# Opening by pairs of batches, the fifth norm and the router's logits inside the cross attention, and expert tiles in straight code

### Which function is being tuned?

```python
# x: (16, 112, 256) tokens; ctx: (16, 375, 256)
# layer 0
q, k, v = x @ Wq + bq, x @ Wk + bk, x @ Wv + bv
x = LN(x + softmax(exp(-(q_sq + k_sq - 2 q k^T))) @ v @ Wo + bo)        # first half of the opening
sim = sigmoid(beta + alpha * ctx @ x^T)                                 # (16, 375, 112)
mask = one_hot(argmax(sim, axis=over the 375 clusters))
agg = (sim * mask) @ x + ctx
x = LN(x + x + (agg / (mask.sum(-1) + 1)) gathered back by sim)         # second half of the opening
x = LN(x + ffn(x))                                                      # hidden width 1024
# layer 1
x = LN(x + attn(x))                                                     # 16 heads, angles from a table
x = LN(x + cross_attention(x, ctx))                                     # 8 heads of 64: "fifth norm"
g = x @ gate_w + gate_b                                                 # the router's logits, 16 experts
y = sum over the best 2 experts of p_e * expert_e(x)                    # silu(x w1 + b1) * (x w3 + b3) @ w2
out = LN(x + y + shared_expert(x))                                      # two shared blocks of width 352
```

### What does the change do?

1. Opening: queries and keys are projected for two batches at a time (224 columns), keys in even iterations and queries in odd ones. The squares are summed over the two halves of the features by GpSimd, so that a batch's distances take four matmuls and not six. The tanh is taken of the similarities with tokens on the partitions, which the argmax needs anyway, and its result is turned by three transposes; the second similarity product, with clusters on the partitions, is gone. Several buffers move into the arena, which grows.
2. The stage of the fifth norm is gone. In the cross attention, the norm of a group of four batches, its transposes (units "L") and its logits (units "G") are inserted in the ring's order some batches later; the last group's follow at the end. The shared expert's weights are loaded during the cross attention.
3. The expert tiles are straight code for 43 tiles, with one expert lookup a tile on TensorE, four x buffers, three bias and three output buffers; SyncE issues loads and stores.

```diff
 # opening, TensorE
-                def project_qk(b):
+                def project_pair(p, w, at, done):
...
-                    for g, w in ((0, wq), (2, wk)):
-                        for m in range(C):
-                            for c in range(C):
-                                mm = nc.tensor.matmul(qk_ps[:, (g + m) * T:(g + m + 1) * T], w[:, c, m * P:(m + 1) * P],
-                                                      k.x_feat[:, c, b * T:(b + 1) * T], start=(c == 0), stop=(c == C - 1))
+                    for m in range(C):
+                        for c in range(C):
+                            mm = nc.tensor.matmul(qk_ps[:, m * 2 * T:(m + 1) * 2 * T], w[:, c, m * P:(m + 1) * P],
+                                                  k.x_feat[:, c, p * 2 * T:(p + 1) * 2 * T], start=(c == 0), stop=(c == C - 1))
...
                 def distances(b):
...
-                    for c in range(C):
-                        nc.tensor.matmul(out, k.ones[:, 0:T], k2[:, lane, c, :], start=False, stop=False)
-                    for c in range(C):
-                        mm = nc.tensor.matmul(out, q2[:, lane, c, :], k.ones[:, 0:T], start=False, stop=(c == C - 1))
+                    pe.wait_ge(square_sums, (p + 1) * 2)
+                    nc.tensor.matmul(out, k.ones[:, 0:T], k2s[:, lane, cols], start=False, stop=False)
+                    mm = nc.tensor.matmul(out, q2s[:, lane, cols], k.ones[:, 0:T], start=False, stop=True)
...
+                def turn_tanh(b):
+                    pe.wait_ge(tanhed, b + 1)
                     if b:
-                        pe.wait_ge(tanhed, b)
+                        pe.wait_ge(sig_ready, b)
                     for j in range(KC):
-                        for c in range(C):
-                            mm = nc.tensor.matmul(simT_ps[0:KT, j * T:(j + 1) * T],
-                                                  ctx_feat[:, lane, c, j * KT:(j + 1) * KT], k.x_feat[:, c, b * T:(b + 1) * T],
-                                                  start=(c == 0), stop=(c == C - 1))
+                        mm = nc.tensor.transpose(thT_ps[0:KT, j * T:(j + 1) * T], th[:, b % 4, j * KT:(j + 1) * KT], k.ident[0:T, 0:T])
 # opening, GpSimd, in add_squares
+                    nc.gpsimd.tensor_tensor(out[:, p % 2, :], src[:, p % 2, 0, :], src[:, p % 2, 1, :], ALU.add).then_inc(square_sums, 1)
 # opening, ScalarE
                 def tanh(b):
-                    act.wait_ge(sims, b + 1)
                     if b >= 4:
-                        act.wait_ge(sig_ready, b - 3)
-                    nc.scalar.activation(th[:, b % 4, :, :], simT_ps[0:KT, 0:KC * T].rearrange("p (j t) -> p j t", j=KC),
-                                         ACT.Tanh, scale=ab[0:KT, 1, 0:1], bias=ab[0:KT, 1, 1:2]).then_inc(tanhed, 1)
+                        act.wait_ge(th_turned, b - 3)
+                    nc.scalar.activation(th[:, b % 4, :], low[:, b % 2, :], ACT.Tanh, scale=-0.5,
+                                         bias=ab[0:T, 1, 1:2]).then_inc(tanhed, 1)
 # order of the cross attention's units
+def last_norm_units(b):
+    units = []
+    if b >= 2 * GB - 1 and b % GB == GB - 1 and b < NB:
+        units += [(("L", half), b // GB - 1) for half in range(2)]
+    if b >= 2 * GB and b % GB == 0:
+        units += [("G", b // GB - 2)]
+    if b == NB + 1:
+        units += [(("L", half), G - 1) for half in range(2)] + [("G", G - 1)]
+    return units
 # cross attention, TensorE
+                def gate_logits(n):
+                    at = cross_bank("G", n)
+                    pe.wait_ge(gate_loaded, 32)
+                    pe.wait_ge(e_emptied, kept_by_act[e_unit[("L", 1), n]])
+                    for i in range(GB):
+                        out, b = ring[0:T, at, i * E:(i + 1) * E], n * GB + i
+                        for c in range(C):
+                            nc.tensor.matmul(out, k.x_feat[:, c, b * T:(b + 1) * T], gate_w[:, c, :], start=(c == 0), stop=False)
+                        mm = nc.tensor.matmul(out, k.ones[0:1, 0:T], gate_b[:, :], start=False, stop=True)
 # cross attention, ScalarE and VectorE, beside the batches
+                    if b > GB and b % GB == 1:
+                        root_last(b // GB - 1)
...
+                    if b > GB and b % GB == 1:
+                        centre_last(b // GB - 1)
+                    if b > GB and b % GB == 2:
+                        normalise_last(b // GB - 1)
+                centre_last(G - 1)
+                normalise_last(G - 1)
 # cross attention, SyncE
+                sp.wait_ge(joined, 2 * G)
+                load_shared_weights(k, sp, own_loaded)
+                sp.wait_ge(own_loaded, 16 * 7)
 # decoder
-            phase_layernorm(k, "ln4_", transpose=True, last=False)
 # expert tiles
-TILES += TILES % 2
...
-                def project(j, lane):
+                def project(j):
+                    e = expert[j % 4] = pe.value_load(tile_expert[0:1, j:j + 1], min_val=0, max_val=E - 1)
                     pe.wait_ge(x_kept, j + 1)
...
-                    e = pe.value_load(tile_expert[0:1, bass.ds(j, 1)], min_val=0, max_val=E - 1)
...
-                def project_out(j, lane):
+                def project_out(j):
...
-                    e = pe.value_load(tile_expert[0:1, bass.ds(j, 1)], min_val=0, max_val=E - 1)
+                    e = expert[j % 4]
...
-                pipelined(pe, TILES, 4, body)
+                for i in range(1, TILES + 4):
+                    if i - 1 < TILES:
+                        turn_x(i - 1)
+                    if 0 <= i - 4 < TILES:
+                        turn_a(i - 4)
+                    if 0 <= i - 2 < TILES:
+                        project(i - 2)
+                    if 0 <= i - 4 < TILES:
+                        project_out(i - 4)
```

More of the change, by code:

```diff
@@ L276, in load_cross_weights, with shared_weights, load_shared_weights @@
     sp.dma_start(affine, k.dram["L1_xattn_affine"]).then_inc(loaded, 16)
+def shared_weights(k):
+    own = k.arena[:, (E - 2) * WEXP:E * WEXP].rearrange("p (e n) -> p e n", e=2)
+    return (own[:, :, 0:2 * C * INTER].rearrange("p e (w n) -> p e w n", w=2 * C),
+            own[:, :, 2 * C * INTER:WEXP].rearrange("p e (c n) -> p e c n", c=3))
+def load_shared_weights(k, sp, loaded):
+    w13, w2 = shared_weights(k)
+    for e in range(2):
+        sp.dma_start(w13[:, e, :, :], k.dram["ffn_w13"][E + e].rearrange("w (c p) n -> p (w c) n", p=P)).then_inc(loaded, 16)
+        sp.dma_start(w2[:, e, 0:2, :], k.dram["ffn_w2"][E + e, 0:2 * P].rearrange("(c p) n -> p c n", p=P)).then_inc(loaded, 16)
+        sp.dma_start(w2[0:INTER - 2 * P, e, 2, :], k.dram["ffn_w2"][E + e, 2 * P:INTER]).then_inc(loaded, 16)
+    sp.dma_start(k.sb13[:, :, :, :], k.dram["ffn_sb13"]).then_inc(loaded, 16)
 RING = FFN_RING
@@ L301, in ring_units @@
             order += [(("V", 3), b + LK - 1)]
+        order += last_norm_units(b)
+    order += last_norm_units(NB + 1)
     unit, kept_by_act, kept = {}, [], 0
@@ L382, in phase_kernel_and_cluster_attention, with queries_at, keys_at @@
         SEL, AVG = 6, 3
+        PAIRS = NB // 2
+        def queries_at(i):
+            return [0] if i == 0 else [(i + 1) // 2] if i % 2 and i < NB - 1 else []
+        def keys_at(i):
+            return [i // 2] if i % 2 == 0 and i < NB else []
         def norms(i):
@@ L431, in _, with add_squares @@
                                allow_small_or_imprecise_dtypes=True).then_inc(rank_made, 1)
+                def add_squares(p, n):
+                    src, out = ((q2, q2s), (k2, k2s))[n]
+                    pool.wait_ge(squared, p * 2 + n + 1)
+                    if p >= 2:
+                        pool.wait_ge(dist, 2 * (p - 1))
+                    nc.gpsimd.tensor_tensor(out[:, p % 2, :], src[:, p % 2, 0, :], src[:, p % 2, 1, :], ALU.add).then_inc(square_sums, 1)
+                for p in range(PAIRS):
+                    add_squares(p, 0)
+                    add_squares(p, 1)
             @block.tensor
@@ L631, in sigmoid @@
                         half = den[:, b % 2, 1, j:j + 1]
-                        one = nc.scalar.activation(sig[:, b % 2, j, :], th[:, b % 4, j, :], ACT.Identity, scale=half, bias=half)
+                        one = nc.scalar.activation(sig[:, b % 2, j, :], thT_ps[0:KT, j * T:(j + 1) * T], ACT.Identity, scale=half, bias=half)
                     one.then_inc(sig_ready, 1)
@@ L653, in _ @@
                         softmax(i - 2)
-                    if i < NB:
-                        squares(i)
+                    for p in queries_at(i):
+                        squares(p, 0)
+                    for p in keys_at(i):
+                        squares(p, 1)
                     if 0 <= i - 9 < NB:
@@ L797, in _ @@
                         average(i - 9)
-                    if i < NB:
-                        take_qk(i)
+                    for p in queries_at(i):
+                        take_pair(p, 0)
+                    for p in keys_at(i):
+                        take_pair(p, 1)
```

(126 more changed lines are left out.)

366 lines of the change are left out of this document (139 added, 227 removed).

### What did one profiled run look like?

One profiled execution on the slowest core, in us unless ns is written; L12 is line 12 of the kernel. 1 busy time (PEld: TensorE's weight loads), 2 busy tenths in 40 slices (PEclk: granted clock), 3 DMA queues, 4 the chain that ended last, 5 costly groups with the idle time before them and its releaser, 6 DMA issues. The chain is left out here.

```text
span 1845.3 us, 23736 instructions
## 1 busy us (share of the span) xinstructions
PE 1642.2 (89%) x8075; PEld 997.3 (54%) x8076; DVE 795.5 (43%) x1843; ACT 704.5 (38%) x1417; POOL 101.0 (5%) x150
## 2 busy tenths in 40 slices
PE   6877879999999999998889999999977998899960
PEld 5755645565555555555445455555545554566640
DVE  3566744147338239246344343333351421333336
ACT  1434431127436436535644545544442110222220
POOL 0000000000100100100100000000000240000015
PEclk9899889999999999999989999999995999999985
DMA  9311201400000000100000000000005621344323
GB/s 283 135 53 60 84 26 68 175 1 1 1 0 1 1 0 1 63 1 17 17 10 13 13 9 18 9 18 1 1 1 184 214 82 48 102 133 129 127 91 107
DMA packets 57694, 106.11 MB, mean 58 GB/s; under 512 B 6074, under 2 KB 36493, under 8 KB 57598
## 3 DMA queue, kind: packets, MB, share of 16 engines
q1 hardware_dynamic: 35518, 70.09, 11.5%
q10 hardware_dynamic: 19008, 27.40, 4.8%
q0 software_dynamic: 3072, 7.34, 1.3%
HBM read 87.77 MB, written 17.04 MB: 57 GB/s over the span
## 5 line engine op out<-in xcount | busy, mean ns | idle before, releaser
L986 PE MATMUL c_ring<-arena 128*128 128x448 f32 x1024 | 391.8, 541 | 3.4 <-DVE arena L1495 3.4
L986 PEld LDWEIGHTS c_ring<-arena 128*128 128x128 f32 x1024 | 192.1, 190 | 186.5 <-issue 179.0
L1757 DVE TENSOR_REDUCE arena<-d_sc_ps 112x2 f32<-112x974 f32 x64 | 75.0, 1172 | 191.2 <-PE d_sc_ps L1130 191.2
L1092 PE MATMUL c_ring<-arena 128*122 128x512 f32 x256 | 123.8, 611 | 5.0 <-ACT arena L1366 5.0
L1076 PE MATMUL c_ring<-arena 128*128 128x487 f32 x256 | 119.1, 594 | 1.7 <-ACT arena L1343 1.7
L1279 ACT ACTIVATE arena<-c_ring,ffn_scale 128x448 f32<-128x448 f32 x64 | 40.2, 633 | 205.4 <-PE c_ring L986 205.3
L972 PE MATMUL c_ring<-x_feat,arena 128*128 128x448 f32 x256 | 100.8, 553 | 0.7 <-PEq L396 0.7
L1393 ACT ACTIVATE arena<-d_sc_ps,arena 112x487 f32<-112x487 f32 x128 | 84.6, 671 | 3.4 <-DVE arena L1757 3.4
L2272 PE MATMUL t_y_ps<-f_weights,t_aT 128*128 (+1 forms) x264 | 67.0, 389 | 12.9 <-issue 10.1
L2343 DVE TENSOR_TENSOR x_feat<-t_gate_ps,t_b 128x352 f32<-128x352 f32 x44 | 23.1, 525 | 125.7 <-PE t_up_ps L2255 78.7
L1142 PEld LDWEIGHTS d_sc_ps<-ident,arena 112*122 112x122 f32 x512 | 50.5, 141 | 47.7 <-issue 47.4
(11 more groups left out here) (325 smaller groups left out, 2683.2 us busy)
## 6 DMA issues: line engine op xcount, KB each, us to landing
t_b<-in_ffn_b ACTq DMA_DIRECT2D x44, 352.0 KB, 3.5
f_weights<-in_ffn_w SPq DMA_DIRECT2D x18, 704.0 KB, 8.0
arena<-in_ctx_tok SPq DMA_DIRECT2D x32, 375.0 KB
arena<-in_ctx_feat SPq DMA_DIRECT2D x16, 375.0 KB, 3.1
d_qk<-in_ctx_tok SPq DMA_DIRECT2D x16, 375.0 KB
sorted_x<-d_qk SPq DMA_DIRECT2D x11, 512.0 KB, 6.1
t_x<-sorted_x ACTq DMA_DIRECT2D x44, 128.0 KB, 3.0
sorted_y<-t_ys ACTq DMA_DIRECT2D x44, 128.0 KB, 3.3
```

The lines of the kernel that those rows point to most:

```text
L986: mm = nc.tensor.matmul(ring[:, at, 0:GN], weight[:, c, o * P:(o + 1) * P], src[:, c, :], start=(c == 0), stop=(c == HC - 1))
L1092: mm = nc.tensor.matmul(ring[0:JT, at, :], kvin[:, lane, c, j * JT:(j + 1) * JT], wkv[:, c, INNER:2 * INNER], start=(c == 0), stop=(c == C ...
L1757: nc.vector.tensor_reduce(mx[:, lane, 2 * p:2 * p + 2], sim_ps[0:T, :, 0:NJ], AX.X, ALU.max, negate=True).then_inc(e_maxed, 1)
```

### How fast was the old version?

| | us |
|---|---|
| median of 3 runs | 1845.13 (1841.63 to 1848.57) |
| the profiled execution's own time | 1847.09 |
| span of the profile | 1845.3 |
| TensorE (PE) busy | 1642.2 (89%) |
| TensorE weight loads (PEld) busy | 997.3 (54%) |
| VectorE (DVE) busy | 795.5 (43%) |
| ScalarE (ACT) busy | 704.5 (38%) |
| GpSimd (POOL) busy | 101.0 (5%) |
| mean granted TensorE clock | 0.947 |

### What was predicted before the run?

TensorE was taken to set the order of all three changed regions. Opening 24, boundary net 12 and tiles 13 us sum to 49 us, giving 1796 us, range 1772 to 1822.

### Did it help?

The edit saved 3.9% of the run time.

| | before | after |
|---|---|---|
| median, us | 1846.85 (1841.63 to 1849.7, 4 runs) | 1775.58 (1771.41 to 1776.88, 4 runs) |
| span of the profile, us | 1845.3 | 1772.9 |
| TensorE busy, us | 1642.2 (89%) | 1591.4 (90%) |
| mean granted clock | 0.947 | 0.950 |

The ratio is 0.9613, with a 95% interval of 0.9585 to 0.9642. So the kernel became 71 us faster, where 49 us were forecast; 1775.58 us lies inside the stated range, near its lower end.

What follows compares the result with a forecast made beforehand.

Steps and rivals of the forecast that it cites:

- Opening: Opening: pairwise projections, fewer distance matmuls and transposes for the second similarity product remove 41 us; 24 us counted as gain.
- The discount: Opening: 24 of 41 us counted, as TensorE idles a quarter on VectorE and ScalarE chains and GpSimd joins one.
- Boundary: Last cross matmuls to shared expert, 50.6 us: 24 us less, but 12 us more inside cross attention; net 12 us.
- Tiles: Expert tiles: one tile fewer, straight code and half the expert lookups together win 13 us.
- 6% of it is idle: Expert tiles: at 4.75 us a tile, TensorE is idle 6% of the time, some 13 us.
- two thirds: Expert tiles: straight code with half the expert lookups wins two thirds of some 13 us idle.
- The 44th tile: Expert tiles: one tile of 44 goes, saving 4.7 us.
- The strongest way to a slower end: Chains pace the opening, inserted norms hold cross attention's ring of banks 35 us beyond other gains: about 1855 us; slower 0.03.

Runs made afterwards that it cites:

- all that is old but the loop: Changed kernel, straight code, but 44 tiles, two lookups behind waits, ScalarE issuing with two buffers, one signal for both projections: 1812.42 us, ratio 0.9798.

### Why was the prediction right in its direction and too small?

The change is faster mainly because the expert tiles lost 37.8 us of the stage's 222.7 us; the opening gave 19.7 us by its one trace, and moving the fifth norm and the logits 13.9 us net. With the old tile stage alone put back the kernel took 1815.2 us, against 1775.6 us with all of the change: 39.6 of the 71 us. The other 32 us are the opening and the boundary together; no run puts the boundary back alone, so its share rests on the two traces.

**Opening: 24 us were forecast, as the part of 41 us of removed TensorE work that would show.** The trace has 19.7 us. The work removed was over-estimated: a batch's projections fell from 2.2 to 1.7 us (1.5 forecast), the sums of squares from 1.2 to 0.8 us (0.6 us less forecast), the second similarity product from 1.8 to 0.5 us, as forecast. That is 2.2 us a batch and 35 us in 16, not 41. The discount was the right kind of step, and of about the right size (19.7 of 35 us showed, 24 of 41 were forecast): TensorE was busy 29.6 of 40 us between 60 and 100 us before and 28.9 after, so the chains through VectorE and ScalarE still leave their gaps. With the second product alone put back the kernel took 1787.9 us, 12.3 us more, for 21 us of TensorE work. What the pairs and GpSimd's sums gave is then about 7 to 10 us of the 19.7, by difference and not by a run; the two were not tried apart. Profiles of six kernels with this same opening have it end between 232.1 and 239.2 us, so one profile gives this stretch only to some 4 us.

**Boundary: 24 us off it and 12 us on top of the cross attention were forecast.** Measured 25.4 and 11.5. From the end of the last cross output to the last logits it took 13.4 us, where 13 were forecast, and the change of stages 9.9, where 10 were. Of the 25.4 us, 1.9 us are a wait for the router's weights that the sum did not have and that is gone too. The inserted work shows in the cross attention of the kernel after at its full price, since TensorE paces that stage (it is busy 100.0 of 100 us between 1200 and 1300 us); busy time between 240 and 1368 us:

```profile
L1184 PE MATMUL c_ring<-e_gate_w,x_feat 128*112 128x16 f32 x32 | 4.3, 249 | 0.0
...
L1185 PE MATMUL c_ring<-e_gate_b,ones 1*112 1x16 f32 x16 | 2.9, 254 | 0.0
L1173 PE MATMUL c_ring<-ident,x_tok 112*128 112x112 f32 x24 | 2.8, 261 | 0.0
```

These are 10.0 us, against the 11.5. The logits of a batch took 1.34 us from start to start at the boundary before, at a granted clock of 0.50 (1.2 GHz), the lower of the two levels, with TensorE idle for 11.8 us right before them; inside the cross attention, at 1.00, they take 0.79 us from start to start (eight batches there; the third group's logits lie behind the last cross output, in the wait for the last norm). ScalarE's square roots need four loads of its function table, 1.28 us each. The three inside the cross attention held up little: TensorE's waits for ScalarE ahead of the scores are 6.4 us in 5 times, against 5.0 us in 5 before. The fourth lies in the last norm's way, between the last cross output and the turns. The old logits also had the shared expert's weights arriving behind them (DMA share 1.06 between 1404.7 and 1426.1 us), so moving the logits pays here together with moving those loads; that was not tried apart.

**Tiles: 13 us were forecast, 37.8 us came. This is the step that failed**: "6% of it is idle", of which "two thirds" would be won. The part it named, half the lookups and no loop, was the smaller one; the new issuer, the further buffers and the signal for each projection had no term. Of its sizes two were wrong and one held.
- The pace. The loop's 6% is not what a tile could lose. Starts of products before lie 4.83 us apart on average (1601.91 to 1698.42 us, 20 tiles), and TensorE's own instructions fit in 4.21 us, as the kernel after shows. That is 0.62 us a tile, 13%, or some 26 us in 43 tiles. Where TensorE stops and starts again, a group of its instructions shows 1.45 or 1.56 us and not 1.35 or 1.46 us, so the busy share hides part of the loss. Counting instructions (200 in 50 us before, 227 after) would have shown it only beside the price of a tile without gaps.
- The start. From the first turn to the first product it took 18.1 us before (1563.70 to 1581.76) and 11.4 us after (1529.72 to 1541.13), 6.7 us that were not in the sum. In the loop TensorE waited 1.72 and 2.43 us for x behind its first turn, and after the longer wait two groups took 2.33 and 2.20 us instead of 1.35 us, at a mean granted clock of 0.61. With x loaded up to four tiles ahead the wait of 2.43 us is gone, and the clock is at 1.00 from 1534.5 us on. This start has a spread: with the same tile code, in the kernel with the second product put back, it took 13.0 us, as the clock stayed at 0.50 for longer.
- The 44th tile, 4.8 us at the old pace against 4.7 forecast, was right.

What held a tile was a ring of waits, through ScalarE, as the trace of the loop before has it: TensorE starts an up projection at 1746.16 us; VectorE waits for its end and adds the biases (1747.63); ScalarE's activation ends at 1748.69; three transfers are issued, which takes until 1750.62; the copies of turned data end at 1751.43; the lookup comes behind the wait, and the product starts at 1752.33. That is 6.17 us from up projection to the next tile's product, where TensorE's own work fills 4.21 + 1.18 = 5.39 us (1.18 us being the time from an up projection's start to the next product's start). The ring is only 0.78 us too long, so each of its parts matters once the others are there: the lookup behind the late wait is 0.7 us of it, the three transfers 1.93 us. The late product then moves the next up projection, 3.03 us behind it where nothing intervenes. Two tiles cost 6.17 + 3.03 = 9.20 us by this sum and 9.66 us by the trace, against 8.42 us without waits. The sum also has the wait ahead of a product in every second tile only, as the trace has. The 0.46 us that it lacks are gaps of 0.2 to 0.4 us ahead of gate projections in the other tiles and what follows them; no run shows their cause.

The runs show how the parts add up. In the straight code of the kernel after, the stage takes 184.8 us. Two lookups behind their waits alone make it 186.1 us. ScalarE as issuer and two buffers alone make it 199.5 us. Both make it 205.6 us. With one signal for both projections, so that VectorE's biases come late, and the 44th tile as well it is 217.9 us, and with the hardware loop 223.3 us. In the kernel's time these are 1775.6, 1779.6, 1790.6, 1798.7, 1812.4 and 1815.2 us. The lookups, which the prediction named, are worth 1.3 us of the stage where the data come early, all of it in the last two products, and 6.1 us where they come late. The largest part is ScalarE as issuer together with the short buffers, 14.7 us. By its trace 4.7 of these lie ahead of the first product, most of it waits for x, 5.0 in three tiles with late x, and 5 are spread over tiles where late copies hold TensorE. Next come the late biases, some 8 us. The loop itself, 3 to 5 us, is small. These are differences of single traces, good to some 2 us each.

The Trainium skill says in "DMA: Bandwidth & Descriptors", section "Issuing engines are not separate DMA queues", that issuing from several engines only saves the sequencer's time to initiate a DMA, which it calls usually small relative to the DMA. By size this trace agrees: issues of 0.34 to 0.37 us in the loop against medians of 3.0 to 3.5 us to landing. But the saved time lay in the ring: 1.93 us between ScalarE's activation and its next copy.

The Trainium skill, "Advanced Engine Details and Errata", section "Control Flow Timing", gives 0.108 us for a compare-and-branch. By it, an estimate for the 19 turns of TensorE's loop is 2.1 us. The two kernels that differ by the loop are 2.8 us apart in time, with overlapping ranges, which agrees but does not settle it.

The strongest way to a slower end, a paced opening and a held ring of banks, did not come about: part of the opening's removed work showed, and TensorE's waits in the feed-forward, attention and cross attention are the same few as before, longest 4.3 us.

### What carries over to other kernels?

Before pricing a software pipeline's slack, add up one turn's instructions without gaps from the trace, and compare it with the distance between the same instruction in two turns; the busy share understates the loss. Then follow one result around all engines until it meets the engine that made it: if that way is longer than the turn, every piece of it counts, the issue of a transfer on a compute engine too, and the pieces are worth more together than each alone. Work moved from a waiting boundary into a stage that TensorE paces costs its full price there, so only the wait and the lower clock are won.

### What did the runs show of the hardware that was not expected?

- A read of a register from memory in TensorE's instruction stream costs nothing that shows behind a wait that is already satisfied: with 86 lookups behind the waits instead of 43 early ones a tile still took 4.21 us. Behind a wait that is met late it costs 0.7 us: from ScalarE's last copy to the product it was 0.84 us with a lookup and 0.15 us without.
- GpSimd's sum of two 128x224 blocks takes 0.66 us while VectorE and ScalarE work, and no engine's wait ends with it; TensorE's longest waits in the opening are, as before, those for VectorE's 112x256 addition (23.5 us in 11 waits between 40 and 210 us after, 24.2 us in 11 between 40 and 232 us before).
- An issue of a DMA takes ScalarE mostly 0.34 to 0.44 us, but three of them, one with a lookup of the expert, part its compute by 1.61 us in straight code without a wait (all that is old but the loop) and by 1.93 or 2.17 us in the loop.
- The same tile code took 11.4 us from its first turn to its first product in one run and 13.0 us in another, as the granted clock left 0.50 at a different point of it.
